# A graph layer's last two blocks of destinations, reordered, with the last one finished in a second set of buffers

## What was changed

Block 18 and block 19 get bodies of their own on VectorE, ScalarE and TensorE; before, block 18 was the last turn of the loop. In block 18 all four parts of the product of n = 8 stand behind its first window, the transpose of n = 9 behind the second, and the product of n = 9 behind the third and fourth; before, that product stood behind the first window of block 19. In block 19 VectorE makes the norm of n = 10 after the second window in place of before it. Block 19's own finish (n = 11 before) becomes number 8 of job 1: its x rows are loaded into `xd` early, its sum and norm are made there, its transpose goes to `acc[0]`, between the third and fourth part of the product of n = 10, and its product follows with its own PSUM and output buffers. The last store goes out in two halves of 512 columns.

```diff
@@ -428,13 +428,18 @@
                     attend_dma(b, other=b - LATER - 2, load=b - LATER)
                 attend_dma(2 * LATER, other=LATER - 2)
                 attend_dma(2 * LATER + 1, other=LATER - 1)
+                sp.wait_ge(x_free[1], LATER)
+                sp.dma_start(xd[0:LAST, :], x[N - LAST:N, :]).then_inc(xd_loaded, 16)
                 with sp.Fori(2 * LATER + 2, TILES - 1) as b:
                     attend_dma(b)
-                attend_dma(TILES - 1, n=LAST)
+                store_rows(TILES - 3, 0, TILES - 2 - LATER)
                 store_rows(TILES - 2, 0, TILES - 1 - LATER)
-                store_rows(TILES - 1, 0, TILES - LATER, LAST)
-                sp.wait_ge(out_stored[0], 16 * (TILES - LATER))
-                sp.wait_ge(out_stored[1], 16 * LATER)
+                for j in range(2):
+                    cols = slice(512 * j, 512 * j + 512)
+                    sp.wait_ge(y_taken[1], 2 * LATER + j + 1)
+                    sp.dma_start(out[N - LAST:N, cols], ends_of[1][0:LAST, cols]).then_inc(out_stored[1], 16)
+                sp.wait_ge(out_stored[0], 16 * (TILES - 1 - LATER))
+                sp.wait_ge(out_stored[1], 16 * (LATER + 2))
             with sp.Else():
                 for sl in range(2):
                     for g in range(GROUPS):
@@ -882,8 +887,12 @@
             def finish_sum(f, end=False):
 
                 v.wait_ge(acc_taken, ENDQ + 1 if end else SPB * (f + 1))
-                v.wait_ge(xt_loaded, 16 * (f + 1))
-                nc.vector.tensor_tensor(xt[:, :], xt[:, :], osum[0][:, 0:D], ALU.add).then_inc(osum_free, 1)
+                if end:
+                    v.wait_ge(xd_loaded, 16 * (LATER + 1))
+                else:
+                    v.wait_ge(xt_loaded, 16 * (f + 1))
+                to = xd if end else xt
+                nc.vector.tensor_tensor(to[:, :], to[:, :], osum[0][:, 0:D], ALU.add).then_inc(osum_free, 1)
                 v.wait_ge(osum_free, f + 1)
 
             def finish_stats(k, n):
@@ -947,19 +956,45 @@
                 if s == 3:
                     finish_norm(1, n)
 
-            def last_block(b):
-
-                n, end = b - 1 - LATER, ENDQ % SPB
+            def next_to_last_block(b):
+
+                n = b - 1 - LATER
                 attend_window(b, 0)
                 finish_sum(b - 1)
                 finish_stats(0, n)
+                attend_window(b, 1)
                 finish_norm(0, n)
-                attend_window(b, 1)
                 finish_out(0, n - 1, 0)
                 finish_out(0, n - 1, 1)
+                diag_er(b + 1)
+                attend_window(b, 2)
+                finish_lo(0, n)
+                finish_residual(0, n)
+                attend_window(b, 3)
+                finish_out(0, n, 0)
+
+            def last_block(b):
+
+                n, end = b - 1 - LATER, ENDQ % SPB
+                attend_window(b, 0)
+                finish_out(0, n - 1, 1)
+                finish_sum(b - 1)
+                finish_stats(0, n)
+                attend_window(b, 1)
+                finish_norm(0, n)
                 attend_window(b, end, end=True)
                 finish_lo(0, n)
+                invert_sums(ENDQ, end, True)
+                finish_sum(b, True)
+                finish_stats(1, LATER)
+                finish_norm(1, LATER)
                 finish_residual(0, n)
+                finish_out(0, n, 0)
+                finish_lo(1, LATER)
+                finish_residual(1, LATER)
+                finish_out(0, n, 1)
+                finish_out(1, LATER, 0)
+                finish_out(1, LATER, 1)
 
             def attend_block(b, more=None, other=None, past=None, own=True):
 
@@ -1125,19 +1160,8 @@
                        lambda b: attend_block(b, more=b - LATER, other=b - LATER - 1, past=b - LATER - 2))
                 attend_block(2 * LATER, other=LATER - 1, past=LATER - 2)
                 attend_block(2 * LATER + 1, past=LATER - 1)
-                looped(2 * LATER + 2, TILES - 1, BLOCK_LINKS, attend_block)
+                next_to_last_block(TILES - 2)
                 last_block(TILES - 1)
-                last = TILES - 1 - LATER
-                invert_sums(ENDQ, ENDQ % SPB, True)
-                finish_sum(TILES - 1, True)
-                finish_stats(0, last)
-                finish_norm(0, last)
-                finish_out(0, last - 1, 0)
-                finish_out(0, last - 1, 1)
-                finish_lo(0, last)
-                finish_residual(0, last)
-                finish_out(0, last, 0)
-                finish_out(0, last, 1)
             with v.Else():
                 step.n = linked
                 v.wait_ge(all_loaded, 48)
@@ -1328,6 +1352,16 @@
                 probs(b, end)
                 finish_hi(0, n)
                 take_acc(SPB * b + end - 1, end - 1, None)
+
+            def next_to_last_block(b):
+
+                n = b - 1 - LATER
+                attend_window(b, 0)
+                attend_window(b, 1)
+                finish_h(0, n, (n, LATER))
+                attend_window(b, 2)
+                finish_hi(0, n)
+                attend_window(b, 3)
 
             def attend_block(b, other=None, others=LATER):
 
@@ -1382,12 +1416,13 @@
                 attend_block(LATER + 1, other=0, others=1)
                 with act.Fori(LATER + 2, 2 * LATER + 1) as b:
                     attend_block(b, other=b - LATER - 1, others=b - LATER)
-                with act.Fori(2 * LATER + 1, TILES - 1) as b:
+                with act.Fori(2 * LATER + 1, TILES - 2) as b:
                     attend_block(b)
+                next_to_last_block(TILES - 2)
                 last_block(TILES - 1)
                 take_acc(ENDQ, ENDQ % SPB, None)
-                finish_h(0, TILES - 1 - LATER, (TILES - 1 - LATER, LATER))
-                finish_hi(0, TILES - 1 - LATER)
+                finish_h(1, LATER, (TILES - 1 - LATER, LATER))
+                finish_hi(1, LATER)
             with act.Else():
                 with act.Fori(0, WBLOCKS) as kb:
                     general_weights_hi(kb)
@@ -1578,17 +1613,35 @@
                         spread_er(b + 1)
                     build_window(b, s)
 
+            def next_to_last_block(b):
+
+                n = b - 1 - LATER
+                for s in range(SPB):
+                    attend(SPB * b + s, s)
+                    if s == 0:
+                        for part in range(4):
+                            finish_product(0, n - 1, part)
+                    if s == 1:
+                        finish_turn(0, n)
+                    if s == 2:
+                        spread_er(b + 1)
+                    if s >= 2:
+                        finish_product(0, n, 2 * (s - 2))
+                        finish_product(0, n, 2 * (s - 2) + 1)
+
             def last_block(b):
 
                 n, end = b - 1 - LATER, ENDQ % SPB
                 attend(SPB * b, 0)
-                for part in range(4):
-                    finish_product(0, n - 1, part)
                 attend(SPB * b + 1, 1)
                 finish_turn(0, n)
                 attend(SPB * b + end, end, start=C - ENDC)
+                for part in range(3):
+                    finish_product(0, n, part)
+                finish_turn(1, LATER)
+                finish_product(0, n, 3)
                 for part in range(4):
-                    finish_product(0, n, part)
+                    finish_product(1, LATER, part)
 
             def attend_block(b, other=None, own=True):
 
@@ -1689,13 +1742,10 @@
                 attend_block(LATER + 1, other=0, own=False)
                 with pe.Fori(LATER + 2, 2 * LATER + 1) as b:
                     attend_block(b, other=b - LATER - 1)
-                with pe.Fori(2 * LATER + 1, TILES - 1) as b:
+                with pe.Fori(2 * LATER + 1, TILES - 2) as b:
                     attend_block(b)
+                next_to_last_block(TILES - 2)
                 last_block(TILES - 1)
-                last = TILES - 1 - LATER
-                finish_turn(0, last)
-                for part in range(4):
-                    finish_product(0, last, part)
             with pe.Else():
                 pe.wait_ge(all_ready, 1)
                 pe.sem_inc(g_used, 4)
```

More of the change, by code:

```diff
@@ L948, in start_other @@
                     finish_norm(1, n)
+            def next_to_last_block(b):
[5 more added lines that the diff above has]
+                finish_norm(0, n)
+                finish_out(0, n - 1, 0)
+                finish_out(0, n - 1, 1)
[5 more added lines that the diff above has]
+                finish_out(0, n, 0)
             def last_block(b):
@@ L953, in last_block @@
                 attend_window(b, 0)
+                finish_out(0, n - 1, 1)
                 finish_sum(b - 1)
                 finish_stats(0, n)
+                attend_window(b, 1)
                 finish_norm(0, n)
-                attend_window(b, 1)
-                finish_out(0, n - 1, 0)
-                finish_out(0, n - 1, 1)
```

(6 more changed lines are left out.)

## The program it belongs to

```python
def gat(h, W, a_l, a_r, src, dst):
    z = jnp.einsum('ni,hif->nhf', h, W)
    el = jnp.einsum('nhf,hf->nh', z, a_l)
    er = jnp.einsum('nhf,hf->nh', z, a_r)
    e = leaky_relu(el[src] + er[dst], 0.2)
    m = segment_max(e, dst, num_segments=N)
    ex = jnp.exp(e - m[dst])
    s = segment_sum(ex, dst, num_segments=N)
    alpha = ex / s[dst]
    return segment_sum(alpha[:, :, None] * z[src], dst, num_segments=N).reshape(N, 1024)

h = jnp.maximum(layernorm(x), 0.0)
x = x + gat(h, W, a_l, a_r, src, dst)
h = jnp.maximum(layernorm(x), 0.0)
Wm = jnp.zeros((1024, 1024)).at[src, dst].add(edge_weight)   # src, dst as row, col
out = x + h @ Wm.T + bias
```

## Where the time went without the edit

| what | value |
| --- | --- |
| time, median of 3 runs | 1276.61 us (1272.98 to 1280.44) |
| the profiled execution's time, and its span | 1277.24 us, 1275.4 us |
| PE busy | 1025.5 us, 80% |
| DVE busy | 1077.3 us, 84% |
| ACT busy | 512.8 us, 40% |
| POOL busy | 723.7 us, 57% |
| DMA queue of the gathers (q0) | 332.67 MB, 68.8% of 16 engines' span |
| chain that ended last | DVE 47%, PE 18%, DMA 16%, issue 13%, POOL 4% |

### Its profile

One profiled execution on the slowest core, in us unless ns is written; L12 is line 12 of the kernel. 1 busy time (PEld: TensorE's weight loads), 2 busy tenths in 40 slices (PEclk: granted clock), 3 DMA queues, 4 the chain that ended last, 5 costly groups with the idle time before them and its releaser, 6 DMA issues.

```text
span 1275.4 us, 39445 instructions
## 1 busy us (share of the span) xinstructions
PE 1025.5 (80%) x15186; PEld 781.4 (61%) x15186; DVE 1077.3 (84%) x2515; ACT 512.8 (40%) x961; POOL 723.7 (57%) x728
## 2 busy tenths in 40 slices
PE   5999999927778877877875668889889879886686
PEld 2444444516667666666765557777777767775575
DVE  6888888759898988998986889999999999988783
ACT  4323222207677776776772232322223232222230
POOL 1010000047777767777677777777777777777720
PEclk9999999968899988989889789999999999988898
DMA  7222222159999999999999999999999999999940
GB/s 257 84 95 99 99 83 75 51 221 388 369 379 380 345 368 372 363 381 359 355 399 352 383 365 392 372 384 401 360 377 409 376 380 397 363 404 384 379 170 29
DMA packets 120145, 389.08 MB, mean 305 GB/s; under 512 B 22877, under 2 KB 26973, under 8 KB 120080
## 3 DMA queue, kind: packets, MB, share of 16 engines
q0 software_dynamic: 101616, 332.67, 68.8%
q1 hardware_dynamic: 18464, 55.52, 11.8%
HBM read 403.63 MB, written 24.75 MB: 336 GB/s over the span
## 4 chain that ended last, share of the span: by engine, by line
DVE 47%; PE 18%; DMA 16%; issue 13%; POOL 4%; DVEq 1%; ACT 0%; POOLq 0%; ACTq 0%
DMA rows<-zrows,idxr 15%; PE acc L1534 8%; DVE work L842 7%; PE acc L1424 4%; DVE work L797 4%; DVE er_e L801 4%; PE acc L1507 4%; POOL rows L516 4%; DVE stats L556 3%; DVE work L600 2%; DVE rs L572 2%; DVE hT_lo L592 2%; PE tb L1424 2%; DVE osum L614 2%; DVE rs L573 1%
## 5 line engine op out<-in xcount | busy, mean ns | idle before, releaser
L516 POOL DMA_INDIRECT rows<-zrows,idxr x704 | 715.0, 1016 | 435.3 <-DMA zrows<-osum 196.5
L1534 PE MATMUL acc<-rows,work 128*32 128x257 bf16 (+1 forms) x11264 | 358.4, 289 | 120.6 <-DVE work L842 114.7
L1534 PEld LDWEIGHTS acc<-rows,work 128*32 128x32 bf16 x11264 | 316.7, 102 | 164.4 <-DVE work L842 88.5
L1507 PE MATMUL acc<-work 128*128 128x256 f32 x576 | 163.0, 448 | 70.7 <-DVE work L782 70.7
L1253 ACT ACTIVATE turn<-logit 128x36 f32<-128x36 f32 x79 | 16.1, 204 | 503.3 <-DVE logit L827 503.3
L842 DVE TENSOR_TENSOR work<-work,turn 128x768 bf16<-128x768 bf16 x235 | 210.2, 949 | 4.3 <-DVE turn L836 0.2
L1424 PE MATMUL acc<-rows,hT_hi 128*128 128x512 bf16 x640 | 194.9, 387 | 9.2 <-DVE er_t L600 3.4
L1507 PEld LDWEIGHTS acc<-work 128*128 128x128 f32 x576 | 128.3, 228 | 105.6 <-DVE work L782 83.4
L1263 ACT ACTIVATE osum<-acc,rden 32x256 f32<-32x256 f32 x316 | 147.1, 465 | 18.7 <-DVE rden L853 13.2
L1306 ACT ACTIVATE work<-iota_w,w_code 128x256 f32<-128x256 f16 x288 | 124.5, 495 | 2.3 <-PE acc L1507 1.5
L1424 PE MATMUL acc<-rows,hT_lo 128*128 128x512 bf16 x320 | 123.3, 385 | 0.0
(11 more groups left out here) (163 smaller groups left out, 1203.1 us busy)
## 6 DMA issues: line engine op xcount, KB each, us to landing
xt<-in_x SPq DMA_DIRECT2D x29, 512.0 KB, 3.7
rows<-zrows,idxr POOLq DMA_INDIRECT x704
zrows<-osum SPq DMA_DIRECT2D x19, 516.0 KB, 2.9
out<-yo SPq DMA_DIRECT2D x11, 512.0 KB
yo<-in_x SPq DMA_DIRECT2D x9, 512.0 KB
rows<-in_L_gnn_W SPq DMA_DIRECT2D x8, 512.0 KB, 8.9
x_d<-xt SPq DMA_DIRECT2D x8, 512.0 KB
xd<-x_d SPq DMA_DIRECT2D x8, 512.0 KB, 7.0
```

Source lines behind the costliest of these rows:

```text
L516: pool.indirect_dma_start(rows[:, sl, c, :], None, zrows[:, :], bass.IndirectOffsetOnAxis(ap=idxr[:, sl, c:c + 1], axis=0), bounds_check=l ...
L1507: ins = mm(acc[0][:, HIGH * s:HIGH * (s + 1)], lows[:, c, :], codes[:, c, :], start=(c == 0), stop=(c == C - 1))
L1534: ins = mm(at[SUB * h:SUB * (h + 1), 0:n], spread[sl][:, c, 2 * h + t, :], z[:, z0:z0 + n], start=(c == start and t == 0 and lo == 0), sto ...
```

## A guess before measuring

Gathers were taken to pace the kernel to about 1220 us, then a serial tail chain from 1236.69 us. Gains of 5.3 us (earlier last product) and 0.3 us (halved store) sum to 5.6 us: 1271.0 us, range 1266 to 1275.5.

## On the chip

About level: a run takes 0.43% less time than it did.

| | before | changed |
| --- | --- | --- |
| median of 6 runs each | 1275.76 us (1272.98 to 1280.44) | 1270.37 us (1267.27 to 1275.38) |
| ratio, 95% interval | 1 | 0.9957 (0.9937 to 0.9977) |
| span of the profiled execution | 1275.4 us | 1273.6 us |
| PE, DVE busy | 1025.5, 1077.3 us | 1021.8, 1077.1 us |

A forecast was written before the change was run, and what follows sets the result against it.

The forecast's parts named there:

- an earlier and warm last product: Tail: last product runs warm, 10.6 us instead of 11.96, ending near 1262.3 us instead of 1267.64, 5.3 us gained.
- The norm is ready while TensorE still works on the preceding product, so TensorE sets the end: Block 19: norm ready during the product of n = 10; TensorE's products and 1 us of transpose end near 1262.3 us.
- The load comes off the chain, so the sum starts near 1241 us and not 1244.67: Block 19: without the 5.15 us wait for x rows, the sum starts once ScalarE has copied the last window.
- The halved last store adds about 0.3 us: End of kernel, after the last addition: storing in two halves adds about 0.3 us to the gain.
- The whole product fits ahead of the second window's attend: Block 18: attend after the whole product of n = 8 starts near 1182.7 us, slot needed at 1183.53; barely fits.
- the way to the other side: Block 18: products ahead of two attends hold up gathers, 10.6 us lost, giving 1281.6 us; slower by over 0.5%: 0.06.
- Moving the preceding block's product out of the last block gains nothing, since VectorE paces those windows: Block 19: taking out the product of n = 9 gains nothing, as VectorE, not TensorE, paces those windows.

## Looking back

### Why the prediction was right, and which of its steps were wrong

I predicted 1271.0 us (1266 to 1275.5), a gain of 5.6 us; measured were 1270.37 us and a gain of 5.4 us. The mechanism of the gain, an earlier and warm last product, was right. That the total came so close is in part luck: the last block gained more than I had (in the traces 9.2 us, of which 3.3 behind the last addition, where I had 0.3), and the new order of the two blocks cost 2.7 us, where I had nothing.

**The main cause.** The last block's own finish no longer shares its buffers with the block before, its x rows are loaded early, and its result is stored in two halves. With these three and the two blocks in their old order, the kernel took 1268.2 us against 1276.43 us before, 0.9947 of its time (0.9926 to 0.9968). The last block's transpose no longer waits until the preceding product has been read out of the shared PSUM, nor its sum for the x rows; the last product follows the preceding one at once, at the full clock. In the changed kernel it starts 39.0 us after the last block's first window instead of 43.5 and takes 10.54 us instead of 11.96, so the last addition starts at 49.6 us instead of 55.5. The second buffers without the early load were not run. That both are needed is argued from the chain: the sum lies on it in the changed kernel, and with the load as before it would start about 3.7 us later there (an estimate, 32.5 less 28.8 us).

**"The norm is ready while TensorE still works on the preceding product, so TensorE sets the end": wrong by 1.0 us, with the end as forecast.** I had the last product end 5.3 us earlier, and between the two traces the last addition starts 5.9 us earlier, counted from the last block's first window. But the norm was not ready: TensorE stood 1.02 us ahead of the last block's transpose until VectorE and ScalarE had made its input; in all five traces with the new finish this wait is there, 0.47 to 1.03 us long. The sum and the norm, not TensorE's product, set the time of that transpose. TensorE was kept at 1.00 of the clock all the same.

**"The load comes off the chain, so the sum starts near 1241 us and not 1244.67": right as a time, incomplete as a cause.** The sum started 28.8 us after the last block's first window instead of 32.5; my figure was 28.9. But taking only the load away brought nothing, 1.0001 of the time before (0.9981 to 1.0021). The sum was 2.2 us earlier; the transpose then waited for the shared PSUM, and the last product, begun 1.6 us earlier at a granted clock of 0.50, took 13.39 us. The wait for the load was the one that ended last; another stood right behind it.

**"The halved last store adds about 0.3 us": mis-sized.** The time from the last addition to the end went from 7.8 us to 4.5. In the changed kernel with the store in one transfer it was 6.5 us in one trace, so there the halves are worth 2.0 us. I took the store for a fixed time with few bytes on top. The trace before had it already: the 68 rows keep the DMA engines busy for about a quarter of the time (in the profile by stretches of one microsecond, share 0.26 and 66 GB/s), so 272 KB last about 4 us, by estimate. Stored as 64 and 4 rows, the share was 0.97. The Trainium skill, page "DMA: Bandwidth & Descriptors", section "Why a DMA increments its semaphore by 16 and not by 1", states the rule: a transfer issued by SyncE is spread over the largest number of engines, up to 16, that divides the slowest dimension on both sides. By that rule 68 rows get 4 engines and 64 rows get 16, and the shares measured here agree. The other 1.3 us of the pair lies in a difference between like transfers: one transfer left 7.8 and 7.7 us with the old finish, 6.3 with only the load made early and 6.5 in the changed kernel. The two long ones move only 12 to 33 GB/s in their last part, where the two short ones move 82 to 86 nearly to their end; why is open.

**"The whole product fits ahead of the second window's attend": failed.** I had the attend of block 18's second window start near 1182.7 us and its slot wanted at 1183.53, so 0.8 us to spare. In the changed kernel GpSimd stood 5.45 us for that slot. Three things made it. Counted from the block's first window, the slot was wanted 2.6 us earlier than in the trace I had read. The attend came 1.9 us later than I had it, since the first window's attend took 7.2 us instead of 5.6, at a granted clock of 0.50 for its first 5 us in place of 3 (my estimate from the shares). And the slot's chunk was gathered 1.46 us after the attend had started, not at its start; this alone is more than the 0.8 us. The new order of the two blocks, with the finish as before, made the kernel slower: 1278.21 us against 1275.68, ratio 1.0021 (1.0003 to 1.0039), or 2.7 us. I had named this as the way to the other side, with 10.6 us of loss, and left it out of the sum. That the stand is what costs the 2.7 us is argued, not shown: with the product split again around the second attend no stand there was over 1.83 us, but the kernel took 0.9947 of the time before, against 0.9957, and these intervals overlap.

**"Moving the preceding block's product out of the last block gains nothing, since VectorE paces those windows": nearly right in size, not in its reason.** The last block took 63.5 us with the new order alone and 63.3 before, where its sum still waited for the load. On top of the new finish, the order saved 1.2 us in the last block (55.2 to 54.1 us): the chain of the kernel before runs through that product, 10.59 us on TensorE at 1220.13 us, so TensorE had a part in the pace. The whole change is still no faster than the new finish alone (0.9957 and 0.9947, intervals that overlap).

### What to carry to other kernels

Before counting a wait as gained, follow the chain past it to the next resource it needs; here a load wait of 5 us hid a wait for shared PSUM that gave the same end. In the last stage, look for a set of buffers that an earlier stage has finished with: together with an early load it lets TensorE's products follow each other and keeps its granted clock up, where the early load alone gave nothing. Look at how many rows the last store has: 68 rows moved at a DMA share near 0.25, 64 rows at 0.97. And where a ring of gathers paces the kernel, the time at which a slot is handed back has to clear its need by more than the scatter between executions, several microseconds here; a margin of one read off a single trace is no margin.

### What was unexpected of the hardware

- A store of 68 rows by 4 KB moved 66 to 82 GB/s at a DMA share near 0.25, and a store of 64 rows 201 GB/s at 0.97, in kernels that differ in nothing else. Two of four transfers of 68 rows slowed to 12 to 33 GB/s in their last part, with no other work on the core.
- An earlier start of the same 96 matmuls at a clock of 0.50 lasted 13.39 us instead of 11.96: begun 1.6 us earlier, they ran about 5.6 us at the low level instead of 2.7, by estimate from the shares of 2 us stretches.
- The time from the issue of a window's last gathered chunk to the window's first use was between 5.0 and 12.4 us in blocks 17 to 19 of the eight traces.
